# A counting sort whose one-hot, first fold and ranks are made a chunk earlier

## The chip, the cores and the metric

One core of a Trainium2 chip runs the whole program. The metric is the device time in microseconds (us), as the median of several executions. Engines: PE is TensorE, DVE is VectorE, ACT is ScalarE, POOL is GpSimd, SP is SyncE.

## The reference

A graph convolution followed by a mixture of experts, over 12500 nodes of 256 features and 200000 edges, all in float32:

```python
x = x + _L0_gnn_ref(_layernorm(x, axis=-1), src, dst, edge_weight, L0_gnn_weight, L0_gnn_b)
x = x + _L0_ffn_ref(_layernorm(x, axis=-1)[None], L0_ffn_gamma, L0_ffn_beta, L0_ffn_Wr, L0_ffn_br,
                    L0_ffn_W1, L0_ffn_b1, L0_ffn_W2, L0_ffn_b2)[0]
```

with, in the first line,

```python
h = jnp.matmul(x, weight)
msgs = edge_val[:, None] * h[edge_col]
out = jax.ops.segment_sum(msgs, edge_row, num_segments=N_NODES)
return out + b
```

`edge_row` is `src`, `edge_col` is `dst` and `edge_val` the edge weights. So for each edge a row of h is fetched, scaled and added to the row of its source node. The second line normalises, picks 2 of 8 experts for each node, and adds the gated sum of two small networks (256 to 512 to 256, gelu).

## The kernel before, in words

The program is written by hand for each engine: each engine has its own list of instructions, and semaphores tie them together. Within an engine the instructions are in program order, so the order in which the lists are written is part of the design. There is no planner.

**The stages.** A short preparation (to about 99 us) loads the edges and makes the tables. Then a counting sort brings the 200000 edges into the order of their source bins (98 bins of 128 nodes), up to about 920 us. Beside it h is computed and stored, and the expert weights are split into two halves of 16 bits each. After it POOL fetches rows of h, PE sums them into bins, and then the router and the experts follow. The change touches the sort and the end of the preparation alone.

**The sort.** The edges lie in 128 partitions of 1568 columns. 28 chunks of 56 columns are handled two to a body, b = 0 (even chunks) and b = 1 (odd chunks), in 14 bodies. Each chunk j goes through these steps:

- DVE, `chunk_hot` (lines 1289 to 1299): a one-hot of the bins of all 56 columns, `hot`, in 14 groups of 4 columns, and the small `pick_row`.
- PE, `start_chunk`, `rank` and `count` (lines 771 to 793): four base matmuls, then for each group g a matmul that adds ranks within the group to one of two PSUM banks, g % 2. Before rank(g + 2) two matmuls count group g into the same bank; they wait until ACT has evacuated group g.
- ACT, `evac` (line 1012): takes each group out of PSUM into `place`.
- DVE, `sort_chunk` (lines 1466 to 1514): adds up `place` over the 98 bins by halves (half fold in line 1476, quarter to sixth in 1482, a reduction), which gives each edge its place, cuts the place into a high and a low part, and makes the low one-hot `lohot`.
- DVE, pieces: four pieces of 14 columns, each a high one-hot (line 1495, shown as `rows`, on whose memory it lies) and the low one-hot times the values (line 1512, `lovals`). Both have two buffers, so that piece s + 2 waits until PE is done with piece s (`s_moved`).
- PE, `spread_tile` (line 800): 28 matmuls for each piece, which bring the values to their places in a grid in PSUM.
- ACT, `row_words` (line 1026): copies the grid of chunk j to `grid_sb`, in the part for chunk j + 1, after `widen(j + 1)` (line 1018).
- DVE, `records` (lines 1460 to 1464): makes records from `grid_sb`, in the part for chunk j + 1, after its low one-hot and ahead of its pieces. It waits for `s_grid`.
- POOL (line 663): 15 indirect scatters write the records to memory. `rec_out` has two buffers.

**The order in the part for chunk j.** DVE: half fold of j, one-hot of j + 1, (even chunks: `node_scale`), the rest of the fold, records of j - 1, the four pieces; ahead of each even chunk the statistics of seven node tiles (`node_stats`, line 1519). PE: bases and ranks of j + 1, the last three groups amid the first piece, then the four pieces of j. ACT: (even chunks: `std_of`), `widen(j)`, `row_words(j - 1)`, all 14 evacuations of j + 1, then node work.

**The node work.** A body also normalises seven node tiles, in pairs n = 0 to 3 (ACT, `normalize`, line 1056), transposes them (PE, `ln_T`, line 812), copies the transposed tiles (ACT, `take_T`, line 1038), multiplies by the weight (PE, `ln_h`, line 822) and copies the product (ACT, `take_h`, line 1045). `ln_h(i, n)` waits for `take_T(i, n)` and for the earlier `take_h`; `ln_T` waits for the earlier `take_T`. In even chunks PE does these between the pieces up to ln_h(1) and ln_T(2), in odd ones ln_h(2), ln_T(3) and ln_h(3). The records of an even chunk therefore come after take_h(1) and take_T(2) in ACT's order.

**Weights.** Bodies 1 to 4 also make the high parts of two experts' weights on ACT (`high_weights`, after the body), the low parts on DVE (`low_weights`, line 1546, after the body, each waiting for its high part), and ACT's queue issues their stores and the next loads ahead of the next body.

**Ahead of the loop.** PE does all ranks of chunk 0 and then the 28 steps of the run table (line 838), for which DVE makes the inputs in two buffers (line 1435).

## Time and profile before

| what | value |
|---|---|
| median of 3 runs | 4164.02 us (4163.4 to 4166.55) |
| the profiled execution | 4174.04 us |
| its span | 4172.3 us |
| PE busy in the span | 3070.3 us (74%) |
| DVE busy | 2712.1 us (65%) |
| POOL busy | 2854.1 us (68%) |
| ACT busy | 895.1 us (21%) |
| the sort: first half fold, last scatter | 99.0 us, 920.3 us |

Rows come from the profiled execution. In a timeline a row has start and length in us, engine, line, operation, out<-in, shapes, the number of instructions merged (x2), and in brackets the idle time ahead of it with what ended it. In a list of waits a row reads: who waited (with its line), for whom, us in total, times, the longest. `psum`, `rows`, `late`, `fold`, `place` and `acc` are memories that several steps share, so a step is told by its line.

### The profile page before, as it was taken

The page shows a single profiled execution, that of the slowest core. Times are in us where ns is not written, and L with a number is a line of the kernel's source. Part 1 is how long each engine was busy: PE and PEld are TensorE (multiplying, and loading weights), DVE is VectorE, ACT ScalarE, POOL GpSimd, SP SyncE. Part 2 cuts the span into 40 slices and gives each one's busy share as a digit, 9 for nine tenths or more (in the row PEclk, how much of TensorE's full clock was granted, in tenths as well). Part 3 has the DMA queues.
Part 4 walks back from the last instruction along what each step waited for, and adds up shares of the span by engine and source line. Part 5 has one row for each costly group of instructions (what it writes and reads, how often), then busy time and mean ns, then how long its engine had stood idle before and what let it go on. Part 6 is the DMA issues. An engine that isn't in the chain of part 4 may idle for free.

```text
span 4172.3 us, 63951 instructions
## 1 busy us (share of the span) xinstructions
PE 3070.3 (74%) x15820; PEld 1977.2 (47%) x15821; DVE 2712.1 (65%) x6680; ACT 895.1 (21%) x1785; POOL 2854.1 (68%) x2581
## 2 busy tenths in 40 slices
PE   4876888848777777787777777767774445999994
PEld 3654566533333333333333333333333445888984
DVE  8898999955555555555555555555547775777773
ACT  2544444410000000000000000000003663444441
POOL 0576887777777777777777777777762775555553
PEclk8988999975666766656676666666655556999997
DMA  1132111103333333333333333333388334555556
GB/s 65 59 115 84 39 38 38 37 25 105 104 105 102 105 104 104 103 105 105 102 106 105 106 106 105 106 106 106 105 81 204 130 107 110 91 91 91 93 92 163
DMA packets 222063, 401.28 MB, mean 96 GB/s; under 512 B 53272, under 2 KB 154445, under 8 KB 219461
## 3 DMA queue, kind: packets, MB, share of 16 engines
q0 software_dynamic: 136320, 282.90, 29.0%
q1 hardware_dynamic: 78020, 100.02, 8.0%
q10 hardware_dynamic: 7552, 16.78, 1.2%
q14 instruction: 148, 1.20, 0.1%
q8 instruction: 23, 0.38, 0.0%
HBM read 303.88 MB, written 108.56 MB: 99 GB/s over the span
## 4 chain that ended last, share of the span: by engine, by line
PE 59%; issue 18%; DVE 10%; POOL 5%; DMA 2%; ACT 2%; DVEq 2%; POOLq 0%; ACTq 0%; SPq 0%
PE psum L912 36%; PE psum L956 11%; PE psum L800 4%; POOL expert_in L702 3%; DVE lohot L1581 2%; PE psum L787 2%; PE psum L822 2%; ACT place L1012 1%; PE psum L782 1%; DMA sums<-rows,node_st 1%; PE psum L788 1%; DVE acc L1590 1%; PE psum L967 1%; POOL runs_out L663 1%; DVEq L462 1%
## 5 line engine op out<-in xcount | busy, mean ns | idle before, releaser
L912 PE MATMUL psum<-rows,lohot 128*128 128x256 f32 x3456 | 1627.6, 594 | 593.0 <-DVE lohot L1581 336.0
L687 POOL DMA_INDIRECT rows<-h_rows,fold x1728 | 1673.7, 969 | 548.3 <-issue 473.3
L912 PEld LDWEIGHTS psum<-rows,lohot 128*128 128x128 f32 x3456 | 797.9, 274 | 1398.9 <-DVE lohot L1581 717.2
L1590 DVE TENSOR_TENSOR acc<-acc,psum 128x256 f32 x1728 | 728.4, 422 | 861.3 <-PE psum L912 850.1
L663 POOL DMA_INDIRECT runs_out<-rec_out,addr x420 | 612.0, 1457 | 302.5 <-issue 296.6
L1581 DVE TENSOR_SCALAR lohot<-ramp,fold 128x128 f32<-128x128 f32 x1728 | 618.0, 364 | 134.8 <-issue 127.6
L726 POOL DMA_INDIRECT sums<-rows,node_st x212 | 334.2, 1576 | 295.4 <-DVE rows L1854 213.2
L1166 ACT CAST fold<-psum 128x32 int32<-128x32 f32 x54 | 10.0, 186 | 2107.3 <-PE psum L895 2069.6
L702 POOL DMA_INDIRECT expert_in<-rows,slot_st x196 | 226.6, 1156 | 125.9 <-issue 63.0
L800 PE MATMUL psum<-lovals,rows 128*128 128x192 bf16 x3136 | 285.6, 247 | 23.1 <-DVE lovals L1512 23.1
L956 PE MATMUL psum<-acc,late 128*128 x2544 | 286.6, 273 | 6.8 <-DVE late L1839 6.8
L956 PE MATMUL psum<-late,acc 128*128 128x256 f16 x2544 | 287.1, 273 | 0.0
L800 PEld LDWEIGHTS psum<-lovals,rows 128*128 128x128 bf16 x3136 | 262.6, 98 | 43.3 <-DVE lovals L1512 29.7
L956 PEld LDWEIGHTS psum<-acc,late 128*128 128x128 f16 x2544 | 246.4, 98 | 35.6 <-issue 7.7
L956 PEld LDWEIGHTS psum<-late,acc 128*128 x2544 | 249.2, 98 | 29.5 <-issue 0.3
L1495 DVE TENSOR_TENSOR rows<-steps_hi,hi 128x3584 bf16<-128x3584 f16 x112 | 226.5, 2022 | 52.3 <-PE psum L800 52.2
L1012 ACT ACTIVATE place<-psum,mask 128x392 uint16<-128x392 f32 x392 | 221.1, 589 | 170.8 <-PE psum L782 167.0
L1254 ACT ACTIVATE rows<-psum,b1T 128x256 f32<-128x256 f32 x424 | 177.8, 471 | 330.5 <-PE psum L956 330.5
L1512 DVE TENSOR_TENSOR lovals<-lohot,vals 128x2688 bf16<-128x2688 bf16 x112 | 173.7, 1551 | 0.0
L1847 DVE SCALAR_TENSOR_TENSOR rows<-psum,acc 128x512 f32<-128x512 f32 x106 | 73.3, 692 | 136.6 <-PE psum L956 117.7
L787 PE MATMUL psum<-hot,rest 128*128 128x392 bf16 x336 | 126.4, 376 | 34.1 <-ACT place L1012 32.4
L1839 DVE TENSOR_TENSOR late<-rows,late 128x512 f16<-128x512 f32 x212 | 146.8, 692 | 7.2
(265 smaller groups left out, 2640.1 us busy)
## 6 DMA issues: line engine op xcount, KB each, us to landing
rows<-h_rows,fold POOLq DMA_INDIRECT x1728, 2.8
late<-expert_in SPq DMA_DIRECT2D x106, 260.0 KB, 3.2
sums<-acc SPq DMA_DIRECT2D x7, 1792.0 KB, 15.8
out_dram<-sums SPq DMA_DIRECT2D x4, 3125.0 KB, 27.2
acc<-in_x_dram SPq DMA_DIRECT2D x13, 896.0 KB
h_rows<-late SPq DMA_DIRECT2D x42, 256.0 KB, 2.9
acc<-in_L_ffn_W_dram ACTq DMA_DIRECT2D x16, 512.0 KB, 9.0
weight_pairs<-acc ACTq DMA_DIRECT2D x8, 1024.0 KB
```

The costliest lines, as they stand in the source:

```text
L663: pool.indirect_dma_start(out=runs_out[:, :], out_offset=bass.IndirectOffsetOnAxis(ap=addr[:, b, r:r + 1], axis=0), in_=rec_out[:, b, r // ...
L687: pool.indirect_dma_start(out=rows[:, slot_k, :], out_offset=None, in_=h_rows[:, :], in_offset=bass.IndirectOffsetOnAxis(ap=rec_idx[:, b, ...
L702: pool.indirect_dma_start(out=expert_in[:, :], out_offset=bass.IndirectOffsetOnAxis(ap=slot_st[0:n, b, c, k:k + 1], axis=0), in_=row_words ...
L726: pool.indirect_dma_start(out=sums[:, :], out_offset=bass.IndirectOffsetOnAxis(ap=node_st[:, sub, h:h + 1], axis=0), in_=ex_y[:, sub, h, : ...
L787: mm(counts(g % 2), rest_m[:, :], hot[:, g], start=False, stop=False, skip_group_check=True)
L800: last = mm(grid[b][:, h].rearrange("p w n -> p (w n)"), hihot[:, piece, k % PTILES, h * P:(h + 1) * P], lovals[:, piece, k % PTILES].rear ...
L912: mm(bank[k % 4][:, 0:D], pick[:, k % 4, :], rows[:, k % PER, :], start=True, stop=True).then_inc(s_sum, 1)
L956: ins = mm(dst_ap, left[a], right[b], start=first and n == 0, stop=last_one and n == 2, skip_group_check=True)
L1012: a.activation(place[:, g], counts(g % 2), ACT.Relu, bias=mask[:, 0:1]).then_inc(s_evac, 1)
L1495: v.tensor_tensor(hot_ap, steps[:, 0:2 * n].rearrange("p (n c) -> p n c", c=2).unsqueeze(1) .broadcast_to([P, hot_ap.shape[1], n, 2]), val ...
L1581: v.tensor_scalar(pick[:, k % 4, :], ramp[:, :], rec_rw[:, b, 0, k:k + 1], rec_rw[:, b, 1, k:k + 1], ALU.is_equal, ALU.mult).then_inc(s_pi ...
L1590: v.tensor_tensor(at, at, bank[k % 4][:, 0:D], ALU.add).then_inc(s_acc, 1)
```

## The change

- DVE: the half fold of chunk j + 1 and the one-hot and pick row of chunk j + 2 stand between pieces 1 and 2 of chunk j. The first half fold and the one-hot of chunk 1 stand ahead of the loop. `node_scale` moves from ahead of the quarter fold to just ahead of the low one-hot.
- PE: in the part for chunk j, bases and ranks 0 and 1 of chunk j + 2 stand between pieces 1 and 2; groups 0 to 2 amid piece 2, groups 3 to 5 amid piece 3, groups 6 to 11 after everything else of the part. Chunk 0's groups are spread over the steps of the run table, and chunk 1's stand whole ahead of the loop.
- ACT: evacuations 0 to 7 of chunk j + 2 stand in the part for chunk j, ahead of `normalize(2)` and `take_h(0)` in even chunks and after `take_h(3)` in odd ones; evacuations 8 to 13 stand in the part for chunk j + 1, after `row_words(j)`.

```diff
--- before.py
+++ after.py
@@ -82,6 +82,7 @@
 EROWS = 2 * P
 NE = (2 * NODES + EXPERTS * (EROWS - 1)) // EROWS
 NE += NE % 2
+HEAD = 6
 FILLS = 16
 assert NRUN * RW % (P * FILLS) == 0
 FILLW = NRUN * RW // (P * FILLS)
@@ -126,7 +127,7 @@
 LN_DVE = ("stats", "aggr", "rstd", "shift")
 PAIRS = 4
 
-SORT = ("half", "quarter", "eighth", "sixth", "sum", "pos", "group", "hi", "hi2", "lo", "lo2", "lohot") \
+SORT = ("quarter", "eighth", "sixth", "sum", "pos", "group", "hi", "hi2", "lo", "lo2", "lohot") \
     + tuple(f"{n}{s}" for s in range(PIECES) for n in ("hihot", "vals"))
 REC = ("idx", "low", "w")
 
@@ -427,7 +428,7 @@
         s_x1 = sem("s_x1")
         s_ramp_t, s_affine = sem("s_ramp_t"), sem("s_affine")
         s_run_past, s_run_to, s_tables = sem("s_run_past"), sem("s_run_to"), sem("s_tables")
-        s_rank, s_evac = sem("s_rank"), sem("s_evac")
+        s_rank, s_evac, s_half = sem("s_rank"), sem("s_evac"), sem("s_half")
         s_sort, s_rec, s_rec_row, s_vals2, s_moved, s_grid = (sem(n) for n in (
             "s_sort", "s_rec", "s_rec_row", "s_vals2", "s_moved", "s_grid"))
         s_scat = sem2("s_scat")
@@ -826,11 +827,10 @@
             start_chunk(0)
             rank(0)
             rank(1)
-            for g in range(GRPS - 2):
-                count_rank(0, g)
-
 
             for j in range(NCH):
+                if j % 2 == 1 and j // 2 < GRPS - 2:
+                    count_rank(0, j // 2)
                 pe.wait_ge(s_run_past, j + 1)
                 for h in range(2):
                     for r in range(RPH):
@@ -841,19 +841,17 @@
             pe.wait_ge(s_par, 16 * 4)
             pe.wait_ge(s_tables, 1)
 
+            start_chunk(1)
+            rank(0)
+            rank(1)
+            for g in range(GRPS - 2):
+                count_rank(1, g)
+
             def sort_chunks(i):
                 for b in range(2):
                     j = 2 * i + b
-                    more = not (is_last(i, BODIES) and b)
-                    if more:
-                        start_chunk(j + 1)
-                        rank(0)
-                        rank(1)
-                        for g in range(9):
-                            count_rank(j + 1, g)
+                    more = not is_last(i, BODIES)
                     for k in range(PTILES):
-                        if more and k % 4 == 0 and k < 12:
-                            count_rank(j + 1, 9 + k // 4)
                         spread_tile(j, b, k)
                     if b:
                         ln_h(i, 2)
@@ -864,16 +862,27 @@
                         ln_h(i, 3)
                     else:
                         ln_T(i, 0)
+                    if more:
+                        start_chunk(j + 2)
+                        rank(0)
+                        rank(1)
                     for k in range(PTILES):
+                        if more and k % 5 == 0:
+                            count_rank(j + 2, k // 5)
                         spread_tile(j, b, 2 * PTILES + k)
                     if not b:
                         ln_h(i, 0)
                         ln_T(i, 1)
                     for k in range(PTILES):
+                        if more and k % 5 == 0:
+                            count_rank(j + 2, 3 + k // 5)
                         spread_tile(j, b, 3 * PTILES + k)
                     if not b:
                         ln_h(i, 1)
                         ln_T(i, 2)
+                    if more:
+                        for g in range(HEAD, GRPS - 2):
+                            count_rank(j + 2, g)
 
             rounds(pe, BODIES, sort_chunks)
 
@@ -1103,11 +1112,14 @@
             a.copy(b1T[:, :], bank[7][:, 0:EXPERTS * KH]).then_inc(s_b1c, 1)
             for g in range(GRPS):
                 evac(0, g)
+            for g in range(HEAD + 2):
+                evac(1, g)
 
             def sort_chunks(i):
                 for b in range(2):
                     j = 2 * i + b
                     more = not (is_last(i, BODIES) and b)
+                    more_ranks = not is_last(i, BODIES)
                     if b == 0:
                         std_of(i)
                     widen(j)
@@ -1116,18 +1128,20 @@
                     elif not is_first(i):
                         row_words(j - 1, 1, None if isinstance(i, int) and i == 1 else i - 1)
                     if more:
-                        for g in range(GRPS):
+                        for g in range(HEAD + 2, GRPS):
                             evac(j + 1, g)
-                    if b == 0:
-                        normalize(i, 0)
-                        normalize(i, 1)
                     if b:
                         take_h(i, 2)
                         take_T(i, 3)
-                    if b:
                         take_h(i, 3)
                     else:
+                        normalize(i, 0)
+                        normalize(i, 1)
                         take_T(i, 0)
+                    if more_ranks:
+                        for g in range(HEAD + 2):
+                            evac(j + 2, g)
+                    if b == 0:
                         normalize(i, 2)
                         take_h(i, 0)
                         take_T(i, 1)
@@ -1463,21 +1477,22 @@
                 dve.wait_ge(s_rec, done(REC, "low", j))
                 v.tensor_tensor(rec_out[:, b, :, :, 2, :], words(5), words(3), ALU.add).then_inc(s_rec, 1)
 
+            def half_fold(n_chunk):
+
+                dve.wait_ge(s_evac, GRPS * n_chunk + GRPS)
+                n = BINS // 2
+                v.tensor_tensor(fold[:, :, :, :], place[:, :, 0:n, :], place[:, :, n:2 * n, :], ALU.add).then_inc(s_half, 1)
+                dve.wait_ge(s_half, n_chunk + 1)
+
             def sort_chunk(i, b, scale):
                 j = 2 * i + b
                 more = not (is_last(i, BODIES) and b)
+                more_ranks = not is_last(i, BODIES)
 
                 def step(name, ins):
                     ins.then_inc(s_sort, 1)
                     dve.wait_ge(s_sort, done(SORT, name, j))
 
-                dve.wait_ge(s_evac, GRPS * j + GRPS)
-                n = BINS // 2
-                step("half", v.tensor_tensor(fold[:, :, :, :], place[:, :, 0:n, :], place[:, :, n:2 * n, :], ALU.add))
-                if more:
-                    chunk_hot(j + 1)
-                if scale:
-                    node_scale(i)
                 for name, n in (("quarter", 24), ("eighth", 12), ("sixth", 6)):
                     step(name, v.tensor_tensor(fold[:, :, 0:n, :], fold[:, :, 0:n, :], fold[:, :, n:2 * n, :], ALU.add))
                 step("sum", v.tensor_reduce(sums4[:, :, :], fold[:, :, 0:6, :].rearrange("p g b c -> p g c b"), AX_X, ALU.add))
@@ -1496,6 +1511,8 @@
                                     .broadcast_to([P, hot_ap.shape[1], n, 2]),
                                     values.unsqueeze(2).broadcast_to([P, hot_ap.shape[1], n, 2]), ALU.is_equal).then_inc(s_sort, 1)
 
+                if scale:
+                    node_scale(i)
                 against(LO // 2, lohot[:, :, :].rearrange("p t (n c) -> p t n c", c=2), steps_lo, lo2[:, :, :])
                 dve.wait_ge(s_sort, done(SORT, "lohot", j))
                 if b:
@@ -1504,6 +1521,10 @@
                     records(j - 1, 1, None if isinstance(i, int) and i == 1 else i - 1)
                 dve.wait_ge(s_vals2, j + 1)
                 for s in range(PIECES):
+                    if s == 2 and more:
+                        half_fold(j + 1)
+                    if s == 2 and more_ranks:
+                        chunk_hot(j + 2)
                     t = slice(s * PTILES, (s + 1) * PTILES)
                     if s >= 2 or not (is_first(i) and b == 0):
                         dve.wait_ge(s_moved, PIECES * j + s - 1)
@@ -1548,6 +1569,8 @@
                                                op1=ALU.subtract).then_inc(s_wlow, 1)
 
 
+            half_fold(0)
+            chunk_hot(1)
             sort_chunks(0)
             with dve.Fori(1, SPLITS + 1) as i:
                 sort_chunks(i)
```

## Rows read from the trace of the kernel before

**Rows 1.** One body: us; busy us of PE, PEld, DVE, ACT, POOL; granted clock, DMA, GB/s
```profile
565.50:620.50 55.00, 45.88 (x350) 32.38 (x350) 49.97 (x69) 25.92 (x52) 43.84 (x31) 0.91 0.13 37
```

**Rows 2.** Waits of DVE over the sort: us in total, times, longest
```profile
DVE rows L1495 <- PE psum L800: 52.2, 42, 2.6
```

**Rows 3.** Timeline of DVE, body 565 to 622 us: start, length
```profile
565.51 1.56 DVE L1476 TENSOR_TENSOR fold<-place 128x2744 uint16<-128x2744 uint16 x1
...
570.63 1.76 DVE L1482 TENSOR_TENSOR fold<-fold 128x1344 uint16<-128x1344 uint16 x3
...
576.12 2.02 DVE L1495 TENSOR_TENSOR rows<-steps_hi,hi 128x3584 bf16<-128x3584 f16 x1
...
579.52 2.02 DVE L1495 TENSOR_TENSOR rows<-steps_hi,hi 128x3584 bf16<-128x3584 f16 x1
...
591.44 1.58 DVE L1476 TENSOR_TENSOR fold<-place 128x2744 uint16<-128x2744 uint16 x1
...
596.27 1.76 DVE L1482 TENSOR_TENSOR fold<-fold 128x1344 uint16<-128x1344 uint16 x3
...
601.09 0.23 DVE L1460 SCALAR_TENSOR_TENSOR rec_out<-grid_sb 128x64 f32<-128x64 f32 x1
...
601.63 2.02 DVE L1495 TENSOR_TENSOR rows<-steps_hi,hi 128x3584 bf16<-128x3584 f16 x1
...
617.44 2.38 DVE L1519 BATCH_NORM_STATS2 stats<-acc 128x6 f32 x7
...
620.47 1.55 DVE L1476 TENSOR_TENSOR fold<-place 128x2744 uint16<-128x2744 uint16 x1
```

**Rows 4.** Waits of POOL in that body, same columns
```profile
POOL runs_out L663 <- issue: 11.5, 31, 2.3
```

**Rows 5.** Instructions that write runs_out: ns min/median/max, first and last start
```profile
L663 POOL DMA_INDIRECT runs_out<-rec_out,addr x420: 971/1170/2882, 135.8 to 920.3; - x140
```

**Rows 6.** Timeline of ACT, the same body
```profile
592.45 0.59 ACT L1045 COPY late<-psum 128x512 f32<-128x512 f32 x1 [3.51 <-PE psum L822]
...
597.91 0.78 ACT L1018 COPY vals<-late 128x672 bf16 x1
598.58 0.49 ACT L1026 COPY grid_sb<-psum 128x384 f32<-128x384 f32 x1
...
600.54 1.08 ACT L1012 ACTIVATE place<-psum,mask 128x392 uint16<-128x392 f32 x2 [0.28 <-PE psum L782]
```

**Rows 7.** Timeline of PE, the same body
```profile
570.55 1.46 PE L778 MATMUL psum<-base,pick_row 32*128 32x392 bf16 x4 [5.44 <-DVE pick_row L1299]
...
590.49 1.92 PE L822 MATMUL psum<-gw_sb,late 128*128 128x256 f32 x8
592.25 0.60 PE L812 MATMUL psum<-ident,normed 128*128 128x128 f32 x4
592.69 2.47 PE L800 MATMUL psum<-lovals,rows 128*128 128x192 bf16 x28
...
606.24 0.82 PE L800 MATMUL psum<-lovals,rows 128*128 128x192 bf16 x8
...
607.40 0.82 PE L800 MATMUL psum<-lovals,rows 128*128 128x192 bf16 x8
```

**Rows 8.** Timeline of DVE and ACT, a body that splits weights
```profile
308.96 2.02 DVE L1495 TENSOR_TENSOR rows<-steps_hi,hi 128x3584 bf16<-128x3584 f16 x1
...
323.58 3.90 ACT L1083 ACTIVATE acc<-acc 128x1024 f16<-128x1024 f32 x4
...
325.70 4.62 DVE L1546 SCALAR_TENSOR_TENSOR acc<-acc 128x1024 f16<-128x1024 f32 x4
...
336.84 0.30 ACT L1049 ACTIVATE std<-mv,eps 128x7 f32<-128x7 f32 x1 [9.36 <-issue]
...
343.69 2.02 DVE L1495 TENSOR_TENSOR rows<-steps_hi,hi 128x3584 bf16<-128x3584 f16 x1
```

**Rows 9.** Timeline of DVE ahead of the sort: the run table
```profile
74.01 18.59 DVE L1435 TENSOR_SCALAR rows<-rows,starts_T 99x2048 f16<-99x2048 f16 x26 [10.96 <-PE psum L838]
```

## The prediction

> **What bounds the kernel now.** I read the busy time by stretch first. The change touches only the counting sort, 28 chunks in 14 bodies of the loop, between 99 and 893 us. In one body of it [rows 1] DVE is busy 50.0 of 55.0 us, PE 45.9, POOL 43.8 and ACT 25.9. Next the waits of DVE: over the stage it waits 52.2 us in 42 places for PE to finish a piece [rows 2], 3.7 us a body. Apart from short gaps the rest of the body is DVE work: it sets the pace, and its instructions in order of time [rows 3] are the clock for all that follows. POOL is close behind: it is busy 43.84 us [rows 1] and stands 11.5 us between its scatters [rows 4], only 2.3 us of which, the longest place, is a wait for records; so it has 53.0 us of work in a body. At the end it is late: its last scatter starts at 920.3 us [rows 5].
>
> In [rows 3] the even chunk of the body has its first piece at 576.12, the odd one at 601.63: 25.5 us. The body repeats after 620.47 - 565.51 = 55.0 us, so odd to even takes 29.5 us.
>
> The row to watch is the record step of DVE (line 1460). It needs the grid of the preceding chunk, which ACT copies out of PSUM only after PE's last piece, and in ACT's order only after the node copies and the widening. In [rows 6] this copy starts at 598.58 and takes 0.49 us, so it is there at 599.07; DVE comes for it at 601.09 [rows 3]. The margin is 2.0 us. DVE arrives that late because half fold, one-hot and pick row (591.44 to 596.27, 4.83 us) and the rest of the fold up to the low one-hot (596.27 to 601.09, 4.82 us) lie between the last piece and the records.
>
> **The change, part by part.** I count from the start of a chunk's first piece on DVE, and write r for ranks of the chunk after next.
>
> DVE: nothing is added. The 4.83 us move between pieces 1 and 2; the two small node-scale instructions (0.29 us: 5.12 against 4.83 before the quarter fold) move behind the lo pair. The move covers the waits for a piece: some 3.7 us of a body go. But the records now come 4.82 us after the last piece instead of 9.65.
>
> PE, even chunk. A piece (28 matmuls) takes 2.3 us, plus 0.15 until its result counts; a rank group of three matmuls 0.5 (606.24 to 607.40 is eight matmuls and a group, 1.16); a node product of two tiles 1.76; a transposition of two tiles 0.44 [rows 7]. DVE starts pieces at 0 and 3.4 (576.12 to 579.52 [rows 3]), folds at 6.8, has the pick row at 11.6 and starts pieces at 11.6 and 15.0; values are ready about 3.5 us after a start. PE writes bases and two ranks from 11.8 to 12.9 (half of the 1.46 us of the 570.55 row, which is at the lower clock, and two ranks), waits for the first evacuation, does one group by 14.2, piece 2 with two groups from 15.2 to 18.5, product and transposition to 20.7, piece 3 with three groups to 24.5. Rank 7 issues at 23.7.
>
> ACT is where it turns. Eight evacuations of r now stand in its queue ahead of normalize(2), take_h(0), take_T(1), normalize(3), take_h(1), take_T(2), and behind these, in the next chunk's part, the widening and the grid copy. An evacuation or a copy occupies ACT for 0.49 us (a pair lasts 1.08 [rows 6]). So: evacuation 7 from 24.0; normalize(2), two tiles, to 25.5; take_h(0) 25.5; take_T(1) 26.0 to 26.6. PE may only then start the next product, 26.7; its copy starts 1.96 us later (590.49 to 592.45 [rows 6, 7]), 28.6; take_T(2) 29.1; widening 29.6; the grid copy 0.67 us later (597.91 to 598.58), 30.3 to 30.75. DVE stands before the records from 18.4 + 4.8 = 23.3. It waits 7.5 us, and the even chunk takes 30.8 + 0.54 = 31.3 us in place of 25.5: **5.8 us more**. Behind the waiting instruction stand all four pieces of the odd chunk; PE waits for these and POOL for the records.
>
> The Trainium skill ("TensorE: Matmul & The Clock Gate", the section "Architectural detail") calls the queues of ScalarE and VectorE strictly first in, first out, which speaks against this change. Could take_h(0) and the others overtake the eight evacuations, the grid would be there about 2.2 us earlier in each even chunk and the sum below some 29 us smaller. By that rule it can't; in [rows 6] ACT's instructions come in program order.
>
> Odd chunk: no product waits behind the evacuations. Piece 3 ends on PE at 22.3, evacuation 7 is issued by 22.2, then std, widening and the grid copy to 23.6; DVE comes at 18.4 + 3.0 (node statistics, 617.44 to 620.47) + 5.1 = 26.5. No wait: 4 pieces 13.6, 4.83, 3.03 and 5.78 up to the next piece are 27.2 us in place of 29.5: **2.3 us less**. The six late groups (8 to 13, evacuated after the grid copy at a pair in 1.35 us) end near 28 in the odd and 35 in the even chunk; the next values come at 30.7 and 34.8, so they are hidden, and half_fold finds them done.
>
> Bodies 1 to 4 also split weights [rows 8]. ACT's four high parts (3.90 us) now stand behind evacuation 7, so DVE's four low parts (4.62 us, each needing a high part) start not at 18.4 but at 23.2 and end at 27.6. The two stores and four loads on ACT's queue then hold std back: 6.5 us from the end of the low parts (330.32) to 336.84. So std comes at 34.1, just as DVE, with statistics done at 30.6 and 3.5 us of fold, gets there; next piece at 36.3, in place of 34.7 (308.96 to 343.69): +1.6 us. In body 4 DVE waits for the stores in any case, and I take +2.5. In body 0 the loads (some 5 of those 6.5 us) hold std back: -0.4.
>
> Sum: 13 even chunks (2i, i = 0 to 12) x 5.85 (31.35 against 25.5) = +76.0; chunk 26, which has no ranks and no one-hot behind it, waits for the grid some 2.8 us and saves about one piece wait, +1.6; odd: 8 x -2.3 = -18.4, three weight bodies +4.8, body 4 +2.5, body 0 -0.4. **Ahead of the loop**, chunk 0's ranks no longer stand before the run table: DVE's 10.96 us wait for it goes [rows 9], but each pair of table steps gets 0.5 to 1.0 us of ranks, std of body 0 waits behind eight evacuations, and I take -4 (0 to -6). **At the end** POOL has no arrears: -4 (0 to -5). Together +58. For PE at its lower clock in thinner stretches I add 0.3 us per even chunk (0 to 2: 0 to +26), +4: **+62 us**.
>
> PE's clock: mean granted 0.91 in this body [rows 1]; after 5.44 us without work the base matmuls run at 1.2 GHz (1.46 us for four [rows 7]). In the new even chunk PE is idle 3 to 4 us before its first piece and has gaps after; a low clock in pieces 0 and 1 is mostly absorbed by the wait for the pick row.
>
> POOL's scatters aren't touched. Those met by a one-hot of DVE are long (up to 2882 ns against 1170 in the middle [rows 5]); the same DVE instructions remain. The Trainium skill ("GPSIMD Engine Reference", the section "Specifications") says that GpSimd shares its SBUF interfaces with VectorE; by it POOL's 53 us stay about as they are. With bodies of 58.5 us it has room.
>
> The profiled execution took 4174.04 us, span 4172.3; the median shown is 4164.02. The difference is made in this trace and set on the median: 4164 + 62 = **4226 us**.
>
> **Rivals.**
> (1) The chain to the grid is as short as today, 7.6 us from the last values (591.5, as the next step starts at 591.44, to 599.07): PE takes the ranks in its idle time. Then the grid is there at 26.1, the even chunk takes 26.6, the body 53.9, 14 x -1.1 and the two ends -8: about 4141. If it is shorter still and there before 23.3, POOL's 53.0 us bound the body: 14 x -2.0 - 4 = 4132. For it: ACT is busy only 25.9 of 55 us, and 52.2 us of DVE's waits go. Against: ACT's order. It is faster as soon as the wait in the even chunk is under 4.1 us. Chance 0.09.
> (2) The even wait is 4 us or so and all cancels: 4164. Chance 0.04.
> (3) As forecast: 0.82.
> (4) PE stays at 1.2 GHz through the even chunk's pieces 2 and 3: their 9.3 us and the product's 1.8 double: 13 x 11 more, about 4370. For it: the thinner start of the chunk. Against: the 20 us of dense work that follow there. Chance 0.05.
>
> **Numbers.** 0.2% is 8.3 us, about what a measurement of this kernel can tell from no change. Case 3 with the bounds of its terms (wait 6 to 9 us, clock 0 to 26, ends 0 to -11) reaches 4195 to 4265 and nearly fills 0.8 by itself. Faster 0.09, same 0.04, slower 0.87.
>
> **What would show it.** In the new profile DVE's line for the records waits for ACT grid_sb some 7.5 us in each even chunk (about 95 us over the stage), and the waits of the first high one-hot for PE fall from 52 us to near 0. ACT's copies of h come right behind eight evacuations. Bodies take 58 to 59 us, long and short chunks alternating at 31.3 and 27.2. POOL shows gaps of 3 us and more between chunks. Without that wait, or with bodies under 55 us, the forecast is wrong; with bodies over 62 us it was PE's clock.

## The result and the profile after

| | before | after |
|---|---|---|
| median | 4165.28 us (4 runs, 4163.4 to 4168.64) | 4274.63 us (4 runs, 4269.7 to 4274.87) |
| the profiled execution | 4174.04 us | 4269.7 us |
| its span | 4172.3 us | 4268.0 us |

The ratio is 1.0259 (95% interval 1.0241 to 1.0277): the kernel is slower by 109 us. Forecast were +62 and at most 4265. The sign and the wait that makes the loss came as forecast, the size did not. The profiled pair differs by 95.7 us, 14 us less than the medians, because the profiled execution of before was 9 us above its median and that of after 5 us below; a breakdown of the trace explains the 95.7.

Windows of the kernel after: four whole bodies (chunks 14 to 21). Columns as in [rows 1]: window, length, busy PE, PEld, DVE, ACT and POOL with instructions, granted PE clock, DMA share, GB/s.

```profile
584.20:830.60 246.40, 193.59 (x1401) 142.59 (x1401) 198.96 (x265) 102.22 (x210) 166.10 (x120) 0.90 0.11 33
```

A body takes 61.6 us against 55.0, and no engine has more to do: DVE is busy 49.7 us of it (50.0 before [rows 1]). So the time went into waiting. The waits of DVE and two of PE over the sort, longest sums first:

```profile
DVE rec_out L1474 <- ACT grid_sb L1035: 140.4, 15, 11.2
...
PE psum L823 <- ACT late L1047: 25.4, 13, 2.0
DVE acc L1567 <- ACT acc L1092: 22.7, 4, 6.7
...
DVE rstd L1549 <- ACT std L1058: 6.6, 8, 3.6
...
DVE rows L1510 <- PE psum L801: 1.9, 2, 1.1
```

DVE's 52.2 us of waits for pieces [rows 2] are 1.9 us, as the change means them to be. In their place DVE waits 140.4 us for the grid, in 15 places, up to 11.2 us. The second row is the step where PE starts the second product only after ACT's copy of the transposed tiles: exactly once in each of 13 even chunks. The third is DVE behind the high parts of the weights.

DVE over one even chunk (16), a timeline as in [rows 3]:

```profile
646.41 2.02 DVE L1510 TENSOR_TENSOR rows<-steps_hi,hi 128x3584 bf16<-128x3584 f16 x1
...
653.23 1.58 DVE L1484 TENSOR_TENSOR fold<-place 128x2744 uint16<-128x2744 uint16 x1
654.96 3.02 DVE L1307 TENSOR_TENSOR hot<-numbers,bins 128x5488 bf16<-128x5488 bf16 x1
657.89 0.25 DVE L1313 TENSOR_SCALAR pick_row<-ones,ident 128x128 bf16<-128x128 bf16 x1
658.05 2.02 DVE L1510 TENSOR_TENSOR rows<-steps_hi,hi 128x3584 bf16<-128x3584 f16 x1
...
664.86 1.76 DVE L1497 TENSOR_TENSOR fold<-fold 128x1344 uint16<-128x1344 uint16 x3
...
668.46 1.09 DVE L1510 TENSOR_TENSOR lohot<-steps_lo,lo 128x1792 bf16<-128x1792 bf16 x1
...
680.44 0.22 DVE L1474 SCALAR_TENSOR_TENSOR rec_out<-grid_sb 128x64 f32<-128x64 f32 x1 [10.89 <-ACT grid_sb L1035]
...
680.98 2.02 DVE L1510 TENSOR_TENSOR rows<-steps_hi,hi 128x3584 bf16<-128x3584 f16 x1
```

Counted from 646.41, half fold at 6.8, third piece at 11.6, quarter fold at 18.4, low one-hot done at 23.1: DVE's own steps are the forecast's to 0.2 us. Then it stands 10.89 us where 7.5 were forecast, with all four pieces of the next chunk behind the waiting instruction.

What it waited for, ACT in the same chunk (as [rows 6]):

```profile
671.89 0.59 ACT L1021 ACTIVATE place<-psum,mask 128x392 uint16<-128x392 f32 x1 [0.73 <-PE psum L783]
672.38 1.08 ACT L1065 ACTIVATE normed<-acc,shift,rstd 128x256 f32 x2
673.36 0.57 ACT L1054 COPY late<-psum 128x512 f32<-128x512 f32 x1
673.83 0.59 ACT L1047 COPY late<-psum 128x512 f32<-128x512 f32 x1
674.30 0.61 ACT L1065 ACTIVATE normed<-acc,shift,rstd 128x256 f32 x1
677.96 0.59 ACT L1054 COPY late<-psum 128x512 f32<-128x512 f32 x1 [3.04 <-PE psum L823]
678.62 0.59 ACT L1047 COPY late<-psum 128x512 f32<-128x512 f32 x1
679.10 0.76 ACT L1027 COPY vals<-late 128x672 bf16 x1
679.76 0.48 ACT L1035 COPY grid_sb<-psum 128x384 f32<-128x384 f32 x1
```

The order is the forecast's, line by line: evacuation 7, normalize, take_h(0), take_T(1), a wait for the product, take_h(1), take_T(2), widening, grid. Evacuation 7 starts 25.5 us after the first piece (forecast 24.0) and the grid copy ends at 33.8 (30.75). PE shows the missing 3 us (as [rows 7]):

```profile
658.28 0.82 PE L779 MATMUL psum<-base,pick_row 32*128 32x392 bf16 x4 [1.43 <-DVE pick_row L1313]
...
661.59 1.78 PE L801 MATMUL psum<-lovals,rows 128*128 128x192 bf16 x10 [0.87 <-DVE lovals L1533]
...
664.15 1.22 PE L801 MATMUL psum<-lovals,rows 128*128 128x192 bf16 x10
...
669.05 0.99 PE L801 MATMUL psum<-lovals,rows 128*128 128x192 bf16 x10
...
674.47 3.45 PE L823 MATMUL psum<-gw_sb,late 128*128 128x256 f32 x8 [1.95 <-ACT late L1047]
```

Ten matmuls of a piece take 0.99 us at 2.4 GHz and 1.78 us at 1.2 GHz. After the short idle stretches around the start of piece 2 it is at the lower level (+1.5 us up to evacuation 7), and after 1.95 us without work the product takes 3.45 us. Two chunks on, in chunk 18, the same product after the same gap:

```profile
736.36 1.99 PE L823 MATMUL psum<-gw_sb,late 128*128 128x256 f32 x8 [1.95 <-ACT late L1047]
```

The granted clock in three windows (columns as above): piece 2 of chunk 16, its late product, and the same product of chunk 18.

```profile
661.20:664.60 3.40, 3.01 (x16) 2.39 (x17) 3.40 (x3) 0.35 (x2) 2.80 (x2) 0.50 0.02 4
674.90:678.20 3.30, 3.30 (x11) 2.54 (x10) 0.00 (x0) 0.26 (x2) 0.00 (x0) 0.50 0.86 248
736.36:738.35 1.99, 1.99 (x10) 1.73 (x11) 0.00 (x0) 0.45 (x1) 0.00 (x0) 1.00 0.57 176
```

All 13 even chunks have a low stretch around piece 2; in chunks 0, 10, 14, 16, 20 and 22 the product is slow as well (3.1 to 3.6 us), in the others it takes 1.99 us. So the even chunks come in two lengths: 32.3 to 32.5 us (chunks 6, 12, 18 and 24), where only the stretch around piece 2 is slow and that stretch is short, and 34.2 to 34.8 us, where the product is slow too, or (chunks 2, 4 and 8) the first stretch lasts from 14 to 21 us after the first piece.

**Where the 95.7 us lie**, first piece to first piece in the two traces:

| term | forecast | measured |
|---|---|---|
| ahead of the first piece | -4 | -1.4 (108.71 to 107.30) |
| 13 even chunks | +76, and +4 for the clock | +109.7 (25.4 to 33.9 on average) |
| odd chunk of body 0 | -0.4 | -2.9 |
| odd chunks of bodies 1 to 3 | +4.8 | +11.8 |
| odd chunk of body 4 | +2.5 | +2.4 |
| 8 other odd chunks | -18.4 | -18.0 |
| chunk 26 | +1.6 | +2.1 |
| POOL's end after the last chunk's first piece | -4 | -3.6 (47.10 to 43.47) |
| sum at the last scatter | +62 | +100.1 |
| all that follows the sort | 0 | -4.4 |

### The profile page after: what moved, and what is told of

Its sections match the earlier page's. It is cut to its first block, busy times and chain, and to the rows that moved or that the text cites. A ratio compares the mean times of both kernels' runs of the same rounds, so it can differ in the third digit from the quotient of the medians.

```text
span 4268.0 us, 63978 instructions
## 1 busy us (share of the span) xinstructions
PE 3093.6 (72%) x15820; PEld 2008.9 (47%) x15821; DVE 2708.9 (63%) x6680; ACT 890.6 (21%) x1785; POOL 2811.8 (66%) x2581
## 4 chain that ended last, share of the span: by engine, by line
PE 54%; issue 19%; DVE 14%; POOL 5%; DMA 2%; DVEq 2%; ACT 1%; ACTq 1%; POOLq 0%; SPq 0%
PE psum L921 35%; PE psum L965 11%; POOL expert_in L703 3%; DVE lovals L1533 3%; PE psum L801 3%; DVE rows L1510 2%; DVE lohot L1604 2%; PE psum L823 1%; DMA sums<-rows,node_st 1%; DVE fold L1484 1%; PE psum L976 1%; DVE acc L1613 1%; DVEq L463 1%; POOL rows L688 1%; PE psum L783 1%
## 5 line engine op out<-in xcount | busy, mean ns | idle before, releaser
L921 PEld LDWEIGHTS psum<-rows,lohot 128*128 128x128 f32 x3456 | 789.1, 272 | 1407.3 <-DVE lohot L1604 719.0
L664 POOL DMA_INDIRECT runs_out<-rec_out,addr x420 | 574.2, 1367 | 440.3 <-issue 435.7
L801 PE MATMUL psum<-lovals,rows 128*128 128x192 bf16 x3136 | 333.6, 265 | 69.6 <-DVE lovals L1533 69.5
L801 PEld LDWEIGHTS psum<-lovals,rows 128*128 128x128 bf16 x3136 | 292.0, 106 | 124.5 <-DVE lovals L1533 96.9
L965 PEld LDWEIGHTS psum<-late,acc 128*128 x2544 | 249.2, 98 | 29.4 <-issue 0.4
L965 PEld LDWEIGHTS psum<-acc,late 128*128 128x128 f16 x2544 | 246.4, 98 | 35.0 <-issue 7.1
```

The lines of the kernel that those rows point to most:

```text
L664: pool.indirect_dma_start(out=runs_out[:, :], out_offset=bass.IndirectOffsetOnAxis(ap=addr[:, b, r:r + 1], axis=0), in_=rec_out[:, b, r // ...
L801: last = mm(grid[b][:, h].rearrange("p w n -> p (w n)"), hihot[:, piece, k % PTILES, h * P:(h + 1) * P], lovals[:, piece, k % PTILES].rear ...
L921: mm(bank[k % 4][:, 0:D], pick[:, k % 4, :], rows[:, k % PER, :], start=True, stop=True).then_inc(s_sum, 1)
L965: ins = mm(dst_ap, left[a], right[b], start=first and n == 0, stop=last_one and n == 2, skip_group_check=True)
```

## The experiments

Two theories of the loss. A: ACT's order holds the grid back, as forecast, since the eight evacuations wait for PE's late ranks ahead of node copies that PE itself waits for. C: PE's clock adds the rest, since the new order leaves PE short gaps, and it pays in each for what DVE waits for. Ratios are against the kernel before on the same chip (medians 4167.53, 4171.01 and 4168.08 us in the three sets); "after" is 4274.63. Differences to it are between medians of different chips, so they carry up to 6 us of the chips' own. Matmuls called fill are extra work whose sums nobody reads.

**e1: the order of ACT alone.** Evacuations 5 to 7 of even chunks go behind take_T(1).

```diff
-                        for g in range(HEAD + 2):
+                        for g in range(HEAD + 2 if b else 5):
                             evac(j + 2, g)
                     if b == 0:
                         normalize(i, 2)
                         take_h(i, 0)
                         take_T(i, 1)
+                        if more_ranks:
+                            for g in range(5, HEAD + 2):
+                                evac(j + 2, g)
```

> The changed kernel, but in even chunks ACT does only evacuations 0 to 4 ahead of normalize(2), take_h(0) and take_T(1), and evacuations 5 to 7 after them. Theory A (ACT's order holds the grid back): PE's wait of 1.95 us before the product of nodes 2 and 3 goes and the copies behind it come 2 to 2.5 us earlier; the even chunk falls from 33.9 to about 31.5 us, and DVE's wait for the grid from 140 us over the stage to about 110: 25 to 35 us less than the changed kernel, a median of 4240 to 4250. If the shorter gap also keeps PE's clock up, another 10 to 20 us less. Theory B (the lower clock alone makes the wait longer, ACT would have been idle anyway): under 10 us less, 4265 or more.

4233.64 us, ratio 1.0163 (1.0146 to 1.018): 41 us less than after. DVE waits 98.4 us for the grid instead of 140.4, and steady even chunks take 30.3 us. Theory A holds: no work was removed, three evacuations only went behind two copies. Not all of the 41 us is the order by itself. PE's gap of 1.95 us before the late product goes as well, and the product takes 1.92 us in all 13 even chunks instead of up to 3.6. Where no low stretch meets the pieces 2 and 3 (chunks 10 and 14) the grid is there 28.56 us after the first piece, against 30.75 in such chunks of e4 below: 2.2 us a chunk, some 29 us in 13 chunks, are the order; the rest, some 12 us, is an estimate of what the clock gave back. The Trainium skill ("TensorE: Matmul & The Clock Gate", the section "Architectural detail") calls ScalarE's queue strictly first in, first out; the 42 us less of waiting agree with it.

**e4: PE's clock alone.** Fill matmuls stand in the gaps, 30 in a body.

```diff
                         ln_T(i, 0)
+                        fill_in(8)
...
                     if not b:
+                        fill_in(10)
                         ln_h(i, 1)
...
                             count_rank(j + 2, g)
+                    if b:
+                        fill_in(12)
```

> The changed kernel with 30 extra matmuls of 320 columns a body on PE whose result nobody reads, in three places where PE waits: before the bases of the next ranks, before the product of nodes 2 and 3 in even chunks, and after the late ranks of odd chunks. Theory C (what the forecast missed, 2.6 us per even chunk, is PE's lower clock): granted clock of the stage near 1.0, the product of 1.76 us at full clock in every even chunk in place of 3.45, even chunks at 31.3 to 32 us instead of 33.9, so 25 to 35 us less than the changed kernel: 4240 to 4250. Theory D (the missing time is PE's waits on ACT and not the clock): no gain, or a loss of up to 10 us for the extra matmuls: 4270 to 4285.

4244.95 us, ratio 1.0191 (1.0173 to 1.0208): 30 us less than after, with more work for PE. Windows of this kernel over four bodies, then a fill group and the product of chunk 18, then DVE's wait:

```profile
570.10:807.00 236.90, 189.24 (x1513) 140.78 (x1511) 198.99 (x265) 100.47 (x206) 166.12 (x120) 0.99 0.12 34
```
```profile
714.09 1.52 PE L830 MATMUL psum<-numbers,ones 128*128 128x320 bf16 x10
...
716.20 1.99 PE L823 MATMUL psum<-gw_sb,late 128*128 128x256 f32 x8 [0.60 <-ACT late L1057]
```
```profile
DVE rec_out L1484 <- ACT grid_sb L1045: 116.6, 15, 9.5
```

The granted clock is 0.99 instead of 0.90, and PE is busy 189.2 us instead of 193.6 in spite of the fill. In eight even chunks the grid is there at 30.75 or 30.76 us after the first piece, the forecast's 30.75, and these chunks take 31.5 to 31.8 us. The other five (32.4 to 33.2 us) still have a stretch at 1.2 GHz in piece 2. Theory C holds: the clock is worth some 30 us by the medians, of which the 13 even chunks show 23.5 in the two traces.

**e2: the records later.** DVE makes the records ahead of piece 2, not ahead of piece 0.

```diff
-                if b:
-                    records(j - 1, 0, None if is_first(i) else i)
-                elif not is_first(i):
-                    records(j - 1, 1, None if isinstance(i, int) and i == 1 else i - 1)
                 dve.wait_ge(s_vals2, j + 1)
...
                         chunk_hot(j + 2)
+                    if s == 2 and b:
+                        records(j - 1, 0, None if is_first(i) else i)
...
```

> The changed kernel, but DVE makes the records of the chunk before between the one-hot and piece 2, not ahead of piece 0. Theory A (DVE stands before the records while all four pieces queue behind them): DVE's wait for the grid goes, but half_fold then waits for the last evacuation, which comes behind the grid copy on ACT: bodies about 58 us in place of 61.5, 40 to 55 us less than the changed kernel, 4220 to 4235. If PE and ACT were not late by themselves, half_fold would not wait and POOL's 53 us would bound the body: below 4160. Theory E (the wait is only the place where a stage bound by PE shows): no change, 4265 to 4280.

4284.08 us, ratio 1.028 (1.0263 to 1.0297). A miss: nothing is gained. DVE's waits show why:

```profile
DVE rows L1510 <- ACT vals L1027: 141.8, 14, 10.7
```

Before piece 0 DVE now waits for the widened values of its own chunk, which ACT makes just ahead of the grid copy (679.10 and 679.76 above). The wait has two gates 0.7 us apart, and the experiment opened one. **e5** is e1 and e2 together.

> Both edits together: ACT's order mended and the records between the one-hot and piece 2. Theory A: the chain to the last evacuation of an even chunk is 2 to 4 us shorter than with late records alone; bodies of 54 to 56 us, so 4150 to 4190, about the kernel before or a little better. POOL's 53 us of work a body are the floor: not below 4130. Theory E: as the changed kernel, 4265.

4238.56 us, ratio 1.0176 (1.0159 to 1.0193): also missed, for the same gate (`DVE rows L1513 <- ACT vals L1027`, 99.4 us in 14 places). It isn't faster than e1 alone.

**e3: fewer ranks ahead.** HEAD = 3, so no rank stands amid piece 3, and five evacuations instead of eight stand ahead of the node copies.

```diff
-HEAD = 6
+HEAD = 3
...
-                        if more and k % 5 == 0:
-                            count_rank(j + 2, 3 + k // 5)
                         spread_tile(j, b, 3 * PTILES + k)
```

> The changed kernel with HEAD = 3 and no ranks amid piece 3: only evacuations 0 to 4 stand ahead of ACT's copies, and PE's last piece carries no rank groups. Theory A (the time from the last values to the grid is what counts, lengthened by ACT's order and by ranks amid piece 3): that time in an even chunk falls to about 9 us, the chunk to 27.7 us at full clock and 29 with some lower clock, against 33.9; the nine late groups end near 33 us, before half_fold asks for them. 60 to 80 us less than the changed kernel: 4195 to 4215. Theory F (what is taken out amid the pieces comes back as a wait of half_fold for the nine late groups): a wait for place of 3 us or more in each body, 4230 or more.

4201.67 us, ratio 1.0068 (1.0051 to 1.0085): 73 us less than after, as expected, and DVE waits 90.6 us for the grid. Even chunks take 28.7 to 30.7 us, odd ones stay at 27.3. The three ranks amid piece 3 brought nothing: no wait for the half fold appears without them.

**e7: DVE's move alone.** All bases and ranks of the chunk after next stand at the end of a part, and all 14 evacuations after the grid copy. PE's and ACT's order is then that of the kernel before, but for the last three groups, which stood amid the first piece, and for what is done ahead of the loop.

```diff
-HEAD = 6
+HEAD = -2
...
-                    if more:
-                        start_chunk(j + 2)
-                        rank(0)
-                        rank(1)
...
                     if more:
-                        for g in range(HEAD, GRPS - 2):
+                        start_chunk(j + 2)
+                        rank(0)
+                        rank(1)
+                        for g in range(GRPS - 2):
                             count_rank(j + 2, g)
```

> The changed kernel with DVE's order kept, but all bases and ranks of the chunk after next after everything else of PE's part, and all 14 evacuations after the grid copy, as in the kernel before. It has DVE's move without ranks amid the pieces. Theory A: the grid comes 7.6 us after the last values as in the kernel before, DVE waits under 3 us for it, but the 14 groups then end some 10 us after the grid, and half_fold waits 2 to 4 us for them; bodies of 55 to 57 us, 4165 to 4200. Theory G (DVE's move alone, which takes 4.8 us of cover from the grid, costs most of the 109 us): 4230 or more.

4220.79 us, ratio 1.0119 (1.0102 to 1.0136). A miss: I had expected 4165 to 4200, or 4230 and more. Two waits of DVE, and PE in piece 2 of chunk 18:

```profile
DVE rec_out L1469 <- ACT grid_sb L1030: 75.5, 15, 6.0
...
DVE fold L1479 <- ACT place L1016: 38.8, 16, 3.4
```
```profile
682.68 4.66 PE L801 MATMUL psum<-lovals,rows 128*128 128x192 bf16 x28 [4.53 <-DVE lovals L1528]
```

The move alone costs some 50 us. DVE's half fold and one-hot between pieces 1 and 2 open a hole of 4.5 us in PE's list, and the 28 matmuls after it run at 1.2 GHz (4.66 us; 2.47 us before [rows 7]). The ranks that end last now also hold up the half fold.

**e11: e7 with 22 fill matmuls in that hole.**

```diff
                         ln_T(i, 0)
+                    if more:
+                        fill_in(22, b)
                     for k in range(PTILES):
```

> e7_tail_ranks (DVE's move alone, ranks after everything) with 22 extra matmuls of 320 columns ahead of piece 2 of each chunk, where PE stands 4.5 us because DVE makes the one-hot there; their result is read by nobody. Theory C (DVE's move opens this gap on PE, and what follows it runs at 1.2 GHz): piece 2 at full clock (2.5 in place of 4.7 us), the wait for the grid in an even chunk 2 to 2.5 us shorter, so 25 to 35 us less than e7_tail_ranks: 4185 to 4197. Theory D (the gap itself is what costs, not the clock): no gain, 4216 to 4230.

4191.17 us, ratio 1.0057 (1.004 to 1.0074): 29.6 us less than e7.

```profile
662.27 2.48 PE L801 MATMUL psum<-lovals,rows 128*128 128x192 bf16 x28 [1.62 <-DVE lovals L1536]
```

Piece 2 of chunk 18 takes 2.48 us, and the chunk 26.8 instead of 29.3. Theory C holds in a second order of work, with much the same size.

**e12: does before suffer too?** Before, with 26 fill matmuls after each body's last piece.

```diff
                         ln_T(i, 2)
+                    elif more:
+                        fill_in(26, 0)
```

> The kernel before, with 26 extra matmuls of 320 columns after the last piece of each body, where PE stands 5.4 us and the bases and first ranks then run at 1.2 GHz. Theory C: these run at full clock, PE comes to piece 0 of the even chunk some 2 us earlier, DVE's wait of 1.6 us a body for it goes; POOL's 53 us a body leave 2 us: 10 to 25 us less than the kernel before, 4143 to 4157 on a base of 4167. Rival (the waits in the odd chunk and POOL hold the body as it is): no difference, within 6 us of the kernel before.

4162.99 us, ratio 0.999 (0.998 to 0.9999): 5 us, less than the 10 to 25 of theory C and near the rival. DVE's waits for pieces go from 52.2 to 47.0 us. The fill did its work: in bodies 10 and 11 the four base matmuls take 0.82 us instead of 1.46, and the even chunks 24.1 us instead of 25.3. But the odd chunks there take 30.5 instead of 29.5, so the body stays at 54.7 (54.8 before). Before, the 1.2 GHz stretch lies where little waits for it; the cost of the clock belongs to the new order.

**e6: e1 with the high parts of the weights ahead of the odd chunk's evacuations.** The odd chunks of the bodies that split weights had come out longer than forecast; this edit takes away DVE's wait for the high parts.

```diff
+                    if high and b:
+                        high_weights(i)
                     if more_ranks:
...
-            sort_chunks(1)
-            high_weights(1)
+            sort_chunks(1, high=True)
```

> The kernel with ACT's order mended (e1_act_order) and the high parts of the weights ahead of the odd chunk's evacuations 0 to 7. Theory A (in the four weight bodies DVE's low parts wait 21.6 us in total for high parts that stand behind evacuation 7): that wait goes, the odd chunks 3, 5 and 7 fall from 37 to 38.7 us to 34 to 35.5, and the time is 8 to 15 us less than that of e1_act_order: 4219 to 4226. Rival (the same 3.9 us of ACT's work ahead of the ranks delays piece 2 and the grid as much): no difference, 4230 to 4238.

4222.96 us, ratio 1.0123 (1.0107 to 1.014): 11 us less than e1. DVE's wait for the high parts is gone. The odd chunks of bodies 1 to 3 take 35.2, 34.9 and 34.8 us (37.2, 38.0 and 38.7 after); what is left is std, behind the loads: `DVE rstd L1552 <- ACT std L1058`, 17.8 us in 12 places.

**e8: e6, both gates opened.** The records go as in e2, widen(j + 1) between evacuations 4 and 5, evacuations 8 to 13 ahead of the grid copy.

> ACT's order mended, the high parts first, the records between the one-hot and piece 2, the widening of the next chunk between evacuations 4 and 5, and evacuations 8 to 13 ahead of the grid copy. Theory A (DVE is held only by what it waits for on ACT, first the grid copy, and with late records the widening): DVE waits neither for grid_sb nor for vals, only for evacuation 13, 1 to 2 us in a body; bodies of 53 to 54.5 us, bounded by POOL's 53: 4140 to 4165, the first version not slower than the kernel before. Theory E (PE with its waits is the bound whatever DVE waits for): bodies stay at 57 us or more, 4215 or more.

4188.74 us, ratio 1.0042 (1.0028 to 1.0056). The steady body falls to 54.6 us (even 25.2, odd 29.4), so the long wait is gone; I had expected the total lower. The odd chunks of the weight bodies take 39.4 us: the last evacuations come later there, and with them the stores and loads on ACT's queue and std behind these, which in chunk 5 starts 37.3 us after the first piece (32.4 in e6). At the end POOL runs 53.4 us past the last chunk's first piece (43.5 after): the late records start it late, as in e2, which has only this edit and 50.0 us.

**e9: e8 with those two mended and the widening ahead of take_h(0); e10: e9 with 6 fill matmuls in each chunk.**

```diff
+                std_of(i)
                 store_pairs(i)
                 load_weights(i)
...
                 dve.wait_ge(s_sort, done(SORT, "lohot", j))
+                if is_last(i, BODIES):
+                    records(j - 1, 1 - b, i if b else i - 1)
...
                     if more:
+                        fill_in(6, b)
                         start_chunk(j + 2)
```

> e8_free with three more edits: std ahead of the stores and loads of weights on ACT (there DVE waited 20 us for it in four bodies), the widening ahead of take_h(0) (18 us in 13 chunks), and in the last body the records ahead of the pieces again (POOL's last scatter came 6 us later behind the last piece than in the kernel before). Theory A: the first wait goes, the second goes but half is taken back by half_fold's wait for evacuation 13, the third gives 5 us: 4150 to 4165, the same as the kernel before or slightly better. Theory E (PE and ACT with all ranks in flight need 54.6 us a body): only the first and third gain, 4163 to 4172.

> e9_free2 with 6 extra matmuls ahead of the bases of the next ranks. Theory C (PE's lower clock after that gap delays the chain to evacuation 13): granted clock of the stage up, half_fold's wait 0.5 to 1.5 us a body shorter, 5 to 20 us less than e9_free2. Rival (PE is busy enough there already): no difference, or up to 5 us more.

e9: 4166.2 us, ratio 0.9999 (0.999 to 1.0009), no change from before. The odd chunks of bodies 1 to 3 take 35.2, 33.1 and 33.1 us instead of 39.4; POOL's end, at 50.7 us behind the last first piece, is mended in part only. e10: 4152.88 us, ratio 0.9966 (0.9954 to 0.9977), the best version, 15 us under before. Windows over the same stretch and DVE's wait for the last ranks, of e9, then of e10:

```profile
545.00:760.00 215.00, 181.76 (x1373) 137.67 (x1373) 196.17 (x263) 100.12 (x205) 161.55 (x119) 0.90 0.12 34
```
```profile
DVE fold L1493 <- ACT place L1021: 37.8, 16, 3.1
```
```profile
545.00:760.00 215.00, 189.46 (x1469) 145.42 (x1466) 201.47 (x268) 102.16 (x209) 172.88 (x121) 0.93 0.14 39
```
```profile
DVE fold L1500 <- ACT place L1028: 26.6, 15, 2.7
```

With the grid wait gone, the half fold amid the pieces waits for the last evacuations (37.8 us). A few matmuls at the right place raise the clock from 0.90 to 0.93, and with it DVE does 201.5 us of work in the window instead of 196.2. So what the change wanted is to be had, but it is 0.3%, and it takes several other moves.

## Why the prediction was right or wrong

**Right: the place of the wait and how it comes about.** The record step waits for the grid; the eight evacuations, take_h(0), take_T(1), the product and take_h(1) are passed in the order forecast; DVE's own times agree to 0.2 us; e1 and e3 shorten this chain and win 41 and 73 us, and what the forecast gave for the eight evacuations being overtaken, 2.2 us a chunk and some 29 us in all, is what e1 shows for the three that it moved. Odd chunks came out at 27.2 to 27.8 us for 27.2, eight of them at -18.0 for -18.4. DVE's piece waits went to 1.9 us. Rivals 1 and 2 are out.

**Wrong: the term for PE's clock.** It was "0.3 us per even chunk (0 to 2)", +4 in all. Measured are 33.87 - 31.35 = 2.5 us per even chunk, 13 x 2.5 = 33 us. e4 shows it from the other side: in its eight even chunks without a low stretch from piece 2 on, the grid came at the forecast's 30.75, these chunks took 31.5 to 31.8 us, and the kernel was 30 us shorter. The size lay beyond even the upper end of the term. The step behind it is the sentence "a low clock in pieces 0 and 1 is mostly absorbed by the wait for the pick row": it is right as far as it goes (DVE's third piece started at 11.6 us as forecast), but it looks at the pieces 0 and 1 alone, and nothing absorbs a low clock behind the pick row. The trace has the low level in piece 2 (1.78 us for 10 matmuls) and in the product, whose 1.95 us gap the forecast had itself created by having PE wait for take_T(1). Its working gives that product 1.96 us up to the copy, as in [rows 6, 7]; it was 3.49 in chunk 16 (674.47 to 677.96), and slow in six even chunks of 13. Rival 4 (1.2 GHz throughout, +11 us a chunk) had the right cause and four times the size: in chunk 16 only parts of piece 2 and the product were hit, and piece 3 was not. What spoke against it, "the 20 us of dense work that follow there", did not hold: the low stretches lie amid that work. Nor did the sign set for the clock, bodies over 62 us: they took 61.6, and it was the clock all the same.

**Wrong: the weight bodies 1 to 3**, +11.8 for +4.8. In chunk 5 of the kernel after the chain reads, ACT first, then DVE:

```profile
298.09 0.59 ACT L1021 ACTIVATE place<-psum,mask 128x392 uint16<-128x392 f32 x1 [0.74 <-PE psum L783]
298.57 3.88 ACT L1092 ACTIVATE acc<-acc 128x1024 f16<-128x1024 f32 x4
...
310.69 0.30 ACT L1058 ACTIVATE std<-mv,eps 128x7 f32<-128x7 f32 x1 [8.24 <-issue]
```
```profile
299.77 4.63 DVE L1567 SCALAR_TENSOR_TENSOR acc<-acc 128x1024 f16<-128x1024 f32 x4 [6.02 <-ACT acc L1092]
```

The first piece was at 275.16. Evacuation 7 starts at 22.9 (forecast 22.2), and DVE's first low part at 24.6 (23.2): 0.7 us are PE's slower piece 2, another 0.7 the length of the first high part, of which the forecast counted too little. From the end of the low parts to std it is 6.3 us, as forecast (6.5). The other 0.7 us or so a body is the base: the forecast took the 34.7 us of one odd chunk [rows 8], and the other two were 33.65 and 33.70 us. e6 confirms the cause, since without the wait these chunks take 35.0.

**Wrong, small: ahead of the loop**, -1.4 for -4. The 10.96 us wait of [rows 9] went, but the sort's first chunk got a new one, for std behind the evacuations that ACT does first:

```profile
105.86 0.20 DVE L1549 RECIPROCAL rstd<-std 128x7 f32<-128x7 f32 x1 [3.60 <-ACT std L1058]
```

The forecast named that std and priced it too low. The odd chunk of body 0 gave back as much (-2.9 for -0.4), so the two cancel, which is luck.

By size, then, of the 34 us that the traces differ from the forecast: clock 30 us, weight bodies 7 us, the rest of the sort 1 us, and -4.4 us in the stages behind it. In the traces 2.6 of these 4.4 us come bit by bit while POOL fetches rows of h; the cause is open. The remaining 14 us between the profiled pair and the medians is the spread of single executions; the forecast was set on the median.

**The range** was too narrow at its upper end, and not by the clock alone. With each term at its own upper bound (a wait of 9 us, +19.5; the clock, +26; nothing won at the two ends) the working adds up to 58 + 19.5 + 26 + 8, some +112 or 4276, which would have held the measured 4274.6; the range stated from them ends at 4265. The difference of the two traces, +95.7, would have lain inside it.

## What to carry to other kernels

When a step is moved ahead, write out every in-order queue that it passes and follow what is behind it to the next engine: here eight evacuations of 0.49 us, none of them slow, stood for ranks that come late, ahead of copies on which PE itself waited. Each even chunk became 8.4 us longer, and moving three of the eight behind the copies gave 3.1 of them back. When a move opens gaps in TensorE's work, price what follows each gap at both clock levels, above all where the work after the gap is on the path that sets the end. A wait often has more than one gate: before moving the waiting instruction, look at what else the next one needs (e2, e8), and expect the next gate close by (0.7 us here).

## What the hardware showed

In a stretch in which TensorE was busy 193.6 of 246.4 us, and waited for another engine for at most 2.5 us at a time, its mean granted clock was 0.90, and it went between 1.00 and 0.50: the product took 3.45 us after a gap of 1.95 us in chunk 16 and 1.99 us after the same gap in chunk 18, so the same code runs at either level. 30 fill matmuls in a body took the granted clock from 0.90 to 0.99 in four bodies (0.88 to 0.95 over the whole sort) and 30 us off the kernel, although PE does more. The Trainium skill ("TensorE: Matmul & The Clock Gate", the section "A second HAM failure mode: psum-queue depth-cycling") tells of a kernel in which short idle stretches between groups of matmuls make the clock go back and forth; these traces agree, with 0.90 where the gaps are open and 0.99 where they are filled.
